# Second attention: another order of the stacking transfers, the residual's load, the split, the reciprocal and the scaling

**Profiler page.** How to read it: one execution, slowest core, us unless ns; L and a number is a source line. 1 busy time by engine, 2 the same in 40 slices (tenths; PEclk the granted TensorE clock), 3 DMA queues, 4 the chain that set the end, 5 groups by cost and what they waited for, 6 DMA issues and landing times.

```text
span 1452.5 us, 20440 instructions
## 1 busy us (share of the span) xinstructions
PE 1337.9 (92%) x7808; PEld 882.6 (61%) x7808; DVE 791.2 (54%) x976; ACT 671.0 (46%) x1211; POOL 663.4 (46%) x672
## 2 busy tenths in 40 slices
PE   4799999999999997999999999999999999999982
PEld 3566767777776764778888888754444344344321
DVE  5456675667666666132312322367676776677740
ACT  3334443444444335342322233247676676766761
POOL 3157566765756534251001004233565674656433
PEclk9899999999999997999999999999999999999986
DMA  5425334443434353222002021434654556545511
GB/s 187 110 63 139 89 103 103 116 118 87 126 88 126 89 139 110 102 87 87 1 0 87 1 88 62 62 81 73 121 107 87 134 97 126 119 71 114 102 44 59
DMA packets 71472, 134.56 MB, mean 93 GB/s; under 512 B 17944, under 2 KB 23456, under 8 KB 71376
## 3 DMA queue, kind: packets, MB, share of 16 engines
q1 hardware_dynamic: 62864, 123.15, 35.1%
q0 software_dynamic: 8224, 9.52, 2.4%
q10 hardware_dynamic: 288, 0.59, 0.2%
HBM read 56.65 MB, written 13.21 MB: 48 GB/s over the span
## 4 chain that ended last, share of the span: by engine, by line
PE 54%; DVE 13%; DMA 10%; SPq 8%; POOL 7%; issue 4%; ACT 3%; POOLq 0%; DVEq 0%; ACTq 0%
PE ps L25 13%; PE ps L27 12%; PE ps L26 12%; SPq L213 7%; PE ps L1107 5%; PE ps L1118 4%; DVE a_rsum L408 3%; DVE a_mx L398 2%; DMA a_QKS<-a_srcC 2%; DVE a_hT_lo L387 2%; DMA a_flat<-sums_rows 2%; PE ps L301 2%; DMA sums_rows<-a_O 2%; PE ps L1088 1%; POOL a_O L1276 1%
## 5 line engine op out<-in xcount | busy, mean ns | idle before, releaser
L1202 DVE TENSOR_REDUCE a_mx<-ps 128x2 f32<-128x1024 f32 x243 | 293.9, 1222 | 96.1 <-PE ps L1088 96.0
L1166 ACT ACTIVATE a_PT<-ps 128x512 f32<-128x512 f32 x512 | 273.0, 595 | 118.3 <-PE ps L1107 117.8
L1107 PE MATMUL ps<-a_QKS 49*128 49x512 f32 x512 | 201.0, 467 | 22.4 <-DMA a_QKS<-a_mrow 11.1
L398 DVE TENSOR_REDUCE a_mx<-ps 128x1 f32<-128x512 f32 x256 | 162.4, 683 | 94.3 <-PE ps L271 94.1
L1107 PEld LDWEIGHTS ps<-a_QKS 49*128 49x128 f32 x512 | 83.9, 191 | 185.9 <-ACT a_PT L1166 119.9
L1088 PE MATMUL ps<-a_QKS 48*128 48x512 f32 x486 | 189.2, 471 | 5.2 <-DVE a_mx L1202 3.7
L740 DVE TENSOR_TENSOR m_g_lo<-m_g,m_g_hi 128x512 fp32r<-128x512 f32 x64 | 48.0, 750 | 257.4 <-ACT m_g_hi L691 257.0
L359 ACT ACTIVATE a_PT<-ps 128x512 f32<-128x512 f32 x256 | 133.1, 608 | 72.5 <-PE ps L301 72.5
L458 POOL TENSOR_TENSOR a_PT<-a_PT 128x512 f32<-128x512 f32 x112 | 147.9, 1320 | 16.0 <-PE ps L315 16.0
L684 ACT ACTIVATE m_g<-ps,m_b_col 128x512 f32<-128x512 f32 x64 | 44.1, 689 | 235.3 <-PE ps L27 235.1
L1118 PE MATMUL ps<-a_PT,a_V 128*32 128x512 f32 x1024 | 142.6, 630 | 0.2 <-ACT a_PT L1166 0.2
(11 more groups left out here) (141 smaller groups left out, 2560.9 us busy)
## 6 DMA issues: line engine op xcount, KB each, us to landing
a_QKS<-a_srcM SPq DMA_DIRECT2D x128, 128.0 KB, 5.1
a_QKS<-a_srcA SPq DMA_DIRECT2D x126, 96.0 KB, 2.1
a_QKS<-a_srcB SPq DMA_DIRECT2D x126, 96.0 KB, 2.1
a_QKS<-a_srcC SPq DMA_DIRECT2D x126, 96.0 KB, 2.1
a_V<-hT SPq DMA_DIRECT2D x32, 256.0 KB, 3.5
m_stage<-w SPq DMA_DIRECT2D x16, 512.0 KB, 4.7
a_QKS<-a_srcA SPq DMA_DIRECT2D x64, 128.0 KB, 4.6
a_recips<-recips_rows POOLq DMA_DIRECT2D x32, 256.0 KB, 3.7
```

Of the source, the lines that this page charges most:

```text
L398: dve.tensor_reduce(mx[:, q, x:x + 1], psum[:, GEN[(n + q) % len(GEN)], :], AX_X, ALU.max).then_inc(gen_released, 1)
L1107: pe.matmul(psum[:, bank, :], QKS[rows, slot, pair, L + kt * P:L + (kt + 1) * P], QKS[rows, slot, pair, 0:L], start=True, stop=True).then_ ...
L1166: act.activation(PT[:, kt, 2 * a + pair, :], psum[:, c.piece % ST_BANKS, :], ACT.Exp, scale=SCALE).then_inc(ring_done, 1)
L1202: dve.tensor_reduce(mx[:, v % 2, q, pair:pair + 3:2], psum[:, bank:bank + 2, :], AX_X, ALU.max).then_inc(gen_released, 1)
```

**Old kernel.**

| | us |
|---|---|
| median of 3 runs | 1448.03 |
| lowest, highest | 1439.55, 1462.31 |
| the profiled execution | 1454.62 |
| its span | 1452.5 |
| TensorE busy (matmul) | 1337.9 (92%) |
| VectorE busy | 791.2 (54%) |
| ScalarE busy | 671.0 (46%) |
| GpSimd busy | 663.4 (46%) |

**Computes.**

```python
def _L1_xattn_ref(query, context, Wq, Wk, Wv, Wo, bo, heads):
    q = _conv1x1(Wq, query).reshape(B_, H, D, Lq)      # B_ = 8, H = 16, D = 16, Lq = 512
    k = _conv1x1(Wk, context)
    v = _conv1x1(Wv, context)
    ...
    attn = jnp.einsum('bhdi,bhdj->bhij', q, k) * scale
    attn = jax.nn.softmax(attn, axis=-1)
    out = jnp.einsum('bhij,bhdj->bhdi', attn, v).reshape(B_, Cq, Lq)
    return _conv1x1(Wo, out) + bo[None, :, None] + query
```

**Patch.** In `step`, the list of a unit's items, seven items get another place. The residual's load (RL) goes from the start of an image's first unit to step 12 of it. The stacking transfers of the pair's odd unit (STACK with 1) go from step 2 of the even unit to step 10, behind the row of maxima of step 9. SPLIT goes from step 13 of the even unit to step 1 of the odd one. SC goes from step 15 of the even unit to step 3 of the odd one, on VectorE and on GpSimd. OH goes from step 10 of the odd unit to step 14. Nothing else changes.

```diff
--- before.py
+++ after.py
@@ -930,14 +930,14 @@
         g, b = u % GROUPS, u // GROUPS
         before_this = u > 0
         even = u % 2 == 0
-        out = [("RL", b - 1, 0)] * (g == 0 and b > 0)
+        out = []
         for i in range(NST):
             out += [("ST", u, i)]
             v, part = u + 1 + (i + AHEAD) // NST, (i + AHEAD) % NST
             if v < UNITS:
                 out += [("S", v, part)]
-            if i == 2 and even:
-                out += [("STACK", u // 2 + 1, 1)] * (u + 3 < UNITS)
+            if i == 1 and not even:
+                out += [("SPLIT", u // 2 + 2, 0)] * (u + 3 < UNITS)
             if i == 3 and before_this:
                 out += [("AV", u - 1, KT - 1)]
             if i == 4 and even:
@@ -947,7 +947,7 @@
             if i == 5 and even:
                 out += [("Q", u // 2 + 2, 0)] * (u + 4 < UNITS)
             if i == 13 and even:
-                out += [("K", u // 2 + 2, 0), ("SPLIT", u // 2 + 2, 0)] * (u + 4 < UNITS)
+                out += [("K", u // 2 + 2, 0)] * (u + 4 < UNITS)
             if i in (5, 13) and g == 1 and b + 1 < B:
                 out += [("V", b + 1, i // 8)]
             if i in (5, 13) and g == 3 and b > 0:
@@ -960,11 +960,16 @@
                 out += [("M", u + 1, 0)]
             if i == 9 and even:
                 out += [("R", u // 2 - 1, 0)] * before_this
+            if i == 10 and even:
+                out += [("STACK", u // 2 + 1, 1)] * (u + 3 < UNITS)
             if i == 10 and not even:
                 out += [("STACK", (u + 3) // 2, 0)] * (u + 3 < UNITS)
+            if i == 14 and not even:
                 out += [("OH", u // 2 - 1, 0)] * (u > 1)
-            if i == 15 and even:
-                out += [("SC", u // 2 - 1, 0)] * before_this
+            if i == 12 and g == 0:
+                out += [("RL", b - 1, 0)] * (b > 0)
+            if i == 3 and not even:
+                out += [("SC", u // 2 - 1, 0)] * (u > 1)
         return out
 
     END = [("AV", UNITS - 1, KT - 1), ("OC", UNITS // 2 - 2, 0), ("R", UNITS // 2 - 1, 0), ("RL", B - 1, 0),
```

**Predicted.** The prediction took TensorE to bound the second attention, almost never idle except in one place per image. That place costs 5.3 us, 37 us over seven images; about 60% back, 23 us, gave 1425 us, range 1404 to 1446.

**After the run.**

| | before | changed |
|---|---|---|
| median, us | 1451.63 (1439.55 to 1462.31, 4 runs) | 1486.06 (1478.08 to 1488.87, 4 runs) |
| the profiled execution, its span, us | 1454.62, 1452.5 | 1487.89, 1485.8 |

The account below looks back on a forecast made before the run.

Parts of the forecast that it names:

- the row of maxima comes too late behind the bulk: At an image's first unit, SyncE's queue sends the row after the large transfers; 18.3 us of weight-load waits.
- the bulk: On SyncE's queue at an image's first unit: the residual's load and six stacking transfers, taken for 96 and 128 KB each.
- the reciprocal's place four steps later: On VectorE, second attention: about 3.6 us later, covering most of the longest 4.3 us wait for the sums.
- The size of the gain: TensorE, one place per image: idle and lowered clock cost 5.3 us; seven images make 37 us.
- 60% of it back: Of 37 us over seven images, 23 us expected back; some clock dips stay, as late sums meet the bulk transfers.
- the bulk's new place has slack: SyncE's queue, second attention: even units' stacks are needed over a unit later, so moving the transfers is harmless.
- GpSimd's work is only shifted and off the path: Second attention: no other term was on the path, GpSimd's work only moving in time.
- the second stack has a dozen steps: Second attention: the second stack still has a dozen steps, so it is not on the path.
- The way to the other side: Split waits for stacks, GpSimd some 3 us later, sums late; VectorE stalls 3 to 4 us more per image: 1470 us.
- A chance of 0.07: Whole kernel: the chance given to the change making it slower by over 2%.

**Why the prediction was wrong.**

The main cause of the measured outcome: the change makes GpSimd split a pair's projected queries and keys 9.3 to 10.0 us after the row of maxima, where it was 4.0 to 6.8 us, and delays everything behind the split in GpSimd's list with it. The spreading of the reciprocals, two transfers of 256 KB, then meets the next even unit's stack on the DMA engines. That stack lands late; TensorE, in order, stands before it (44.9 us of waits by weight load and matmul in sum, which overlap in part, in place of 4.0 us) and then runs for a while at half its clock. With the spreading cut to a sixteenth of its columns, the others left out, in the otherwise unchanged new order the kernel took 1449.05 us in place of 1486, against 1445.77 us for the kernel before, and these waits fell to 10.7 us: nearly the whole loss goes with the bytes of the spreading.

What delays the split is there twice. The stacking transfers of the odd unit read the split's outputs, so the next split must wait until they have landed; with these transfers alone moved behind the row the kernel took 1488.2 us. And the split was listed four steps later as well; with the transfers put back, and the split, the reciprocal with its spreading, the scaling and the residual's load left at their new places, it took 1488.64 us. Each half of the change loses about 3% without the other, so undoing one of them helps nothing. That the wait is what hurts in the first of these was shown directly: with the transfers moved alone and a second set of outputs, so that the split need not wait for them, the kernel took 1430.18 us, and the second set in the kernel before changed nothing (ratio 0.9989). In the second half the split's own place was not tried apart from the other moves.

Point by point:

- That the row of maxima comes too late behind the bulk at each image's first unit, and that moving it ahead takes this wait away: right. The weight load's waits for it fell from 18.3 to 1.1 us. The stacking transfers were most of the bulk: with them moved alone these waits were 0.8 us, the residual's load still at its old place.
- That the reciprocal's place four steps later spares VectorE most of its stand at the sums: the waits fell, from 15.8 to 5.8 us, but not shown to be for this reason. With the reciprocal and the spreading put back to their old step in the changed kernel they were 4.4 us. Which other move did it stays open, so this was at least in part luck.
- The size of the gain, 5.3 us in each of seven images and 60% of it back, 23 us: never reached in the changed kernel. Where the stacks were moved without harm to the split the kernel gained 1.3% (ratio 0.9831 to 0.9911; 14.6 us between the medians, 1430.18 and 1444.81 us), and the granted clock rose from 0.95 to 0.98. That run moved neither the residual's load nor the reciprocal, and the 60% was a guess, so it does not confirm the sum. The prediction took the six stacking transfers for 96 and 128 KB each; all six are of 128 KB, and the 96 KB ones in the profile belong to the first attention.
- That the bulk's new place has slack, because the stacks are needed over a unit later: this is the step that failed. It asked when the transfers' destination is read and not when their source is needed again. The destination had room: by the program's order it is read 12 steps after the new place (20 after the old one, so "over a unit" was true only of that), and TensorE waited for an odd unit's stack just twice, 0.73 and 0.57 us. The source is needed by the next split, which stood three steps behind the new place in the old order and seven in the changed one; its waits for the stacks rose from 26.6 to 66.5 us.
- That GpSimd's work is only shifted and off the path, and that the second stack has a dozen steps: the other half of the same error. The dozen steps are right, and that stack was issued directly behind its row, as before, but 0.5 MB of spreading now ran beside it; the spreading's landing, 3.8 us in the median before, took 6.6 us.
- The way to the other side, 1470 us by a late split: the right start, with its end in the wrong place. It let the late sums stall VectorE; these waits fell. The stack was what came late, and more was lost, 1486 us. A chance of 0.07 was too small for a chain whose first link, 26.6 us of the split's waits, was already in the rows.

The Trainium skill, page "DMA: Bandwidth & Descriptors", section "Issuing engines are not separate DMA queues", says that transfers started by the scalar, sync or gpsimd engine all run on the same 16 DMA engines and interleave. By that rule the trace agrees: SyncE's stack and GpSimd's spreading, issued about 1 us apart, were in flight together while the share of the 16 engines was 1.08, and both were late.

One thing more came in between. With the reciprocal and the spreading put ahead of the split the kernel took 1469.38 us, and the spreading landed as fast as before the change (3.8 us); but the split stood behind it and the stack was issued late, 5.0 us after its row in the pair looked at, and TensorE's waits for the stack were as long as in the changed kernel (45.9 us in sum). A late split can thus cost by two ways; the second is read from this one trace.

Left open: how the loss divides over the pieces in the changed kernel beyond its main way. Some of it is another wait: the matmul of the projections stood 6.1 us for GpSimd's split of the next input, and 11.5 us with the small spreading. Not tried: the full change with a second set and the split at its old step; the split's later place alone; the residual's load moved alone; the small spreading in the old order, so that a part of what it gave back may be a gain that any order would have.

**What to carry to other kernels.**

When a transfer is moved later, look at both of its ends: who needs what it writes, and who must wait until it has read its source. With the transfers moved alone the destination had twelve steps of slack and the source three, and a second copy of the source (12 KB in each partition) turned a loss of 3.0% into a gain of 1.3%. A small engine far from the limit can still set when large transfers start; follow its list past the delayed item, and see which transfer each shifted one will now meet. When a change has several parts, two of them may each be enough for the loss, and undoing one then shows nothing: test each alone on the old kernel too. And where a wait goes away as forecast, undo the part that was meant to do it: here the wait stayed away.

**What the runs showed of the hardware.**

The price of one stall of TensorE is more than its length. A wait of 3.05 us for the stack was followed by windows of 4 us at a granted clock of 0.56, 0.50 and 0.50, that is at or near the lower of its two levels (1.2 GHz of 2.4 GHz), although TensorE was busy for the whole of the last two. In the kernel before, a shorter one was enough: a stand of 1.44 us, between matmuls that kept TensorE busy for 2.53 of 4 us, was followed by windows at 0.55 and 0.60.

```profile
1207.02 0.49 PE L1107 MATMUL ps<-a_QKS 49*128 49x512 f32 x1 [1.44 <-DMA a_QKS<-a_mrow]
```

Over the attention TensorE's longer busy time, 18.0 us, was a larger part of the loss than its longer idle time, 13.7 us. The Trainium skill, page "TensorE: Matmul & The Clock Gate", section "HAM oscillation — how this bites in real kernels", describes the same pattern: waits for DMA between stretches of matmuls let the clock fall, and the next stretch begins at the low level. The trace agrees, with 1.00 in the window in which the stall of 3.05 us began, 0.56 in the one in which it ended, and 0.50 behind it.
